# A four-layer graph network: layer 2 normalised with channels on partitions, projection and last layer block by block

**Trace summary.** How to read it: one execution, slowest core, us unless ns; L and a number is a source line. 1 busy time by engine, 2 the same in 40 slices (tenths; PEclk the granted TensorE clock), 3 DMA queues, 4 the chain that set the end, 5 groups by cost and what they waited for, 6 DMA issues and landing times.

```text
span 1531.8 us, 20160 instructions
## 1 busy us (share of the span) xinstructions
PE 1299.3 (85%) x4933; PEld 716.6 (47%) x4984; DVE 1056.0 (69%) x1700; ACT 736.8 (48%) x2407; POOL 667.7 (44%) x710
## 2 busy tenths in 40 slices
PE   2699566643776999999999999889999999995997
PEld 1445222211232666666767676644444444442443
DVE  7625799944997899999999999759221154108237
ACT  2204566532664899999999999813100100101010
POOL 2777777776021877777777777200000000010020
PEclk9799899977998999999999999999999999997999
DMA  9612000000011999999999988731101001000001
GB/s 321 216 60 101 9 13 13 7 8 6 7 56 50 361 310 300 304 299 301 303 309 296 307 298 295 242 123 49 55 0 55 0 0 69 0 0 0 0 14 41
DMA packets 81145, 199.18 MB, mean 130 GB/s; under 512 B 24992, under 2 KB 25248, under 8 KB 80800
## 3 DMA queue, kind: packets, MB, share of 16 engines
q0 software_dynamic: 49088, 151.41, 29.9%
q1 hardware_dynamic: 31968, 46.73, 9.2%
HBM read 182.71 MB, written 15.38 MB: 129 GB/s over the span
## 4 chain that ended last, share of the span: by engine, by line
PE 60%; POOL 16%; DVE 11%; issue 9%; DMA 2%; DVEq 1%; ACT 1%; SPq 0%; POOLq 0%
PE ps L1289 16%; POOL records L402 16%; PE ps L1360 11%; PE ps L1269 10%; PE ps L1375 5%; PE ps L1373 5%; PE ps L1333 4%; PE ps L1347 4%; DVE PR L877 3%; PE ps L1322 2%; DMA records<-PV,row_i 1%; DVE VECw L935 1%; PE ps L1127 1%; PE ps L1256 1%; DVE PV L926 1%
## 5 line engine op out<-in xcount | busy, mean ns | idle before, releaser
L402 POOL DMA_INDIRECT records<-PV,row_i x256 | 266.2, 1040 | 106.8 <-issue 105.2
L1269 PE MATMUL ps<-W,ohT 128*128 x806 | 206.1, 387 | 16.5 <-issue 5.0
L1360 PE MATMUL ps<-CT,Xw 128*128 128x512 f32 x384 | 167.0, 597 | 12.9 <-DVE Xw L761 12.9
L463 POOL TENSOR_TENSOR PR<-ACC 128x512 f32<-128x512 f32 x1 | 1.3, 1267 | 368.1 <-DVE ACC L1051 368.1
L882 DVE TENSOR_REDUCE score<-PR 128x32 f32<-128x2048 f32 x71 | 161.4, 2274 | 0.0
L424 POOL DMA_INDIRECT KV<-kv_table,dst_i x140 | 134.6, 961 | 55.7 <-issue 34.5
L547 ACT ACTIVATE TR<-iota_c,recs 128x128 bf16<-128x128 int16 x284 | 90.7, 390 | 79.0 <-DMA recs<-records 62.8
L1216 PE MATMUL ps<-W,oh_b 128*128 128x512 bf16 x280 | 71.2, 400 | 65.8 <-DVE W L845 65.8
L486 ACT ACTIVATE std<-var_e 128x4 f32<-128x4 f32 (+2 forms) x24 | 4.9, 204 | 246.1 <-DVE var_e L755 246.1
L1360 PEld LDWEIGHTS ps<-CT,Xw 128*128 128x128 f32 x384 | 73.5, 192 | 106.1 <-issue 92.3
L1269 PEld LDWEIGHTS ps<-W,ohT 128*128 128x128 bf16 x852 | 78.1, 98 | 95.6 <-DVE PR L877 21.3
(11 more groups left out here) (234 smaller groups left out, 2501.6 us busy)
## 6 DMA issues: line engine op xcount, KB each, us to landing
W<-weights_t SPq DMA_DIRECT2D x6, 1024.0 KB, 6.6
kv_table<-PR SPq DMA_DIRECT2D x8, 516.0 KB, 2.7
Xw<-in_x SPq DMA_DIRECT2D x2, 2048.0 KB, 9.5
records<-PV,row_i POOLq DMA_INDIRECT x256
weights_t<-ACC SPq DMA_DIRECT2D x3, 1024.0 KB, 5.0
weights_t<-KV SPq DMA_DIRECT2D x3, 1024.0 KB, 5.2
KV<-kv_table,dst_i POOLq DMA_INDIRECT x140, 5.8
W<-in_L_gnn_W SPq DMA_DIRECT2D x1, 2048.0 KB, 14.0
```

The source lines that it names most:

```text
L402: nc.gpsimd.indirect_dma_start(out=records[:, :], out_offset=bass.IndirectOffsetOnAxis(ap=row_i[:, t:t + 1], axis=0), in_=rec_src[:, t, :] ...
L1269: last = mm(ps[:, j, :], ohT[:, g % 2, j, :], Qs[:, s, at, :], start=s == 0, stop=s == 2)
L1360: last = mm(bank, X[:, b, m % KC * P:(m % KC + 1) * P], CT[:, b, cols], start=b == 0, stop=b == NB - 1)
```

**Starting point.**

| What | Value |
|---|---|
| Median of three | 1531.94 us |
| The profiled execution: own time, span | 1533.63 us, 1531.8 us |
| Busy: PE, DVE, ACT, POOL | 85%, 69%, 48%, 44% |
| The aggregation matmuls of layer 1 and of layer 2 (L1360), each | 54.93 us |
| Granted TensorE clock, 1378.7 to 1405.2 us / 1405.2 to 1410 us / 1410 to 1415 us | 0.68 / 0.66 / 1.00 |
| Granted TensorE clock, 1000 to 1013 us / 1013 to 1025 us | 0.78 / 1.00 |

**Task.**

```python
# attention block: out.reshape(L, C) @ Wo + bo, then x + att, LayerNorm, silu(z @ W1 + b1) @ W2 + b2
# layer 2
aggr = summed / jnp.maximum(cnt, 1.0)[:, None]
h = aggr @ W_l.T + b_l + x @ W_r.T
mu = jnp.mean(h, axis=0)
var = jnp.mean(jnp.square(h - mu), axis=0)
h_norm = (h - mu) * jax.lax.rsqrt(var + EPS) * gamma + beta
return jax.nn.relu(h_norm)
# around it
x = _layernorm(x + layer(x), axis=-1)
```

**Patch.**

- Layer 2's h is formed with channels on partitions: for each chunk of 128 channels the weights are stationary, two banks of 512 nodes each. `bn_stats` of VectorE gives mean and variance per partition, a few operations on one column give scale and shift, ScalarE drains the banks with relu, scale and bias, and TensorE transposes the result back to nodes on partitions, where VectorE adds X. Matmuls with ones, centring, squares, GpSimd's sums and a 128x512 reciprocal go.
- The transposes of the attention rows and the projection go block by block, the projection two blocks behind.
- In layers 1 and 3 three or four passes over h become two or three, with the gain ahead of the wait for the standard deviation. Layer 3's output goes by single blocks, layer 2's LayerNorm by sizes 1, 1, 2, 2, 2; each layer's aggregation waits for single blocks.
- Layer 2's three parameter vectors are loaded as columns near the start, not broadcast after the attention.

```diff
-        part("oT", 8, "act")
-        part("wo", 8, "dve")
+        for b in range(NB + OT_LAG):
+            if b < NB:
+                part(f"oT{b}", 1, "act")
+            if b >= OT_LAG:
+                part(f"wo{b - OT_LAG}", 1, "dve")
...
-            return {"out2": [(0, 2), (2, 4), (4, 6), (6, 8)], "out3": [(0, 2), (2, 4), (4, 6), (6, 7), (7, 8)]}.get(
+            return {"out2": [(0, 1), (1, 2), (2, 4), (4, 6), (6, 8)], "out3": [(b, b + 1) for b in range(NB)]}.get(
...
@@ scalar
-            drain_T("oT", TR)
+            drain_block_T("oT", TR)
...
-                    for b in range(NB):
-                        act.wait_ge(centred, b + 1)
-                        nc.scalar.activation(SQ[:, b, :], HR[:, b, :], ACT.Square).then_inc(squared, 1)
-                    act.wait_ge(bn_var, 1)
-                    nc.scalar.activation(PR[:, 512:1024], PR[:, 0:512], ACT.Sqrt).then_inc(bn_std, 1)
+                    for cc in range(KC):
+                        root(cc, cc + 1)
+                        act.wait_ge(bn_coef, cc + 1)
+                        for half in range(2):
+                            drain(first[f"hT{cc}"] + half, hnT[:, 2 * cc + half, :], ACT.Relu,
+                                  bias=bn_shift[:, cc:cc + 1], scale=bn_scale[:, cc:cc + 1])
...
@@ vector
+            def gain(v_g):
+                return lambda b: vec.scalar_tensor_tensor(HR[:, b, :], HR[:, b, :], mv[:, b, 0:1], v_g,
+                                                          ALU.subtract, ALU.mult)
+
+            def scaled_plus(v_add):
+                return lambda b: vec.scalar_tensor_tensor(HR[:, b, :], HR[:, b, :], rstd[:, b:b + 1], v_add(b),
+                                                          ALU.mult, ALU.add)
...
                     take_h(layer, lo, hi, v_bias)
-                    ln_stats(HR, lo, hi)
+                    ln_spread(HR, lo, hi)
...
-                    whole(lo, hi, gain_relu_add(v_g, v_b, relu, [lambda b: ln_apply(HR, HR, b)]))
+                    each(lo, hi, gain(v_g))
+                    ln_scale(lo, hi)
+                    for step in steps:
+                        each(lo, hi, step)
                     finish(lo, hi)
...
+            def batch_stats(cc):
+                bias, g, beta = (bn_in[:, i, cc:cc + 1] for i in range(3))
+                for half in range(2):
+                    n = first[f"hT{cc}"] + half
+                    dve.wait_ge(tile_full, n + 1)
+                    last = vec.bn_stats(stats[:, 2 * cc + half, :], ps[:, n % NBANK, :])
+                link(last)
+                link(vec.bn_aggr(mv[:, cc, :], stats[:, 2 * cc:2 * cc + 2, :].rearrange("p a s -> p (a s)")))
+                var_plus_eps(cc, cc + 1)
+                link(vec.scalar_tensor_tensor(bn_centre[:, cc:cc + 1], mv[:, cc, 0:1], bias, bias, ALU.add, ALU.subtract))
+                ln_scale(cc, cc + 1)
+                link(vec.tensor_tensor(bn_scale[:, cc:cc + 1], rstd[:, cc:cc + 1], g, ALU.mult))
+                link(vec.tensor_scalar(bn_centre[:, cc:cc + 1], bn_centre[:, cc:cc + 1], bn_scale[:, cc:cc + 1], -1.0,
+                                       ALU.mult, ALU.mult))
+                vec.tensor_tensor(bn_shift[:, cc:cc + 1], bn_centre[:, cc:cc + 1], beta, ALU.add).then_inc(bn_coef, 1)
+
+            def add_residual(cc, half):
+                n = first[f"res{cc}"] + half
+                at = slice(half * (NB // 2), (half + 1) * (NB // 2))
+                dve.wait_ge(tile_full, n + 1)
+                vec.tensor_tensor(HR[:, at, cc * P:(cc + 1) * P], ps[:, n % NBANK, :].rearrange("p (j n) -> p j n", n=P),
+                                  X[:, at, cc * P:(cc + 1) * P], ALU.add).then_inc(dve_drained, 1)
+
+            for cc in range(KC):
+                batch_stats(cc)
+                if cc:
+                    for half in range(2):
+                        add_residual(cc - 1, half)
+            add_residual(KC - 1, 0)
+            dve.wait_ge(dve_drained, drains(first[f"res{KC - 1}"]))
             for lo, hi in ln_sizes("out2"):
-                whole(lo, hi, gain_relu_add(PR[:, 0:C], VEC[:, 6, :], True, []))
+                if lo == 1:
+                    add_residual(KC - 1, 1)
+                    dve.wait_ge(dve_drained, drains(first[f"res{KC - 1}"] + 1))
                 finish(lo, hi)
...
@@ tensor
-            transposes("oT", onorm_rows, onorm, 0)
-            pe.wait_ge(ld_wo, 16)
-            for b in range(NB):
-                n = first["wo"] + b
-                pe.wait_ge(act_drained, drains(first["oT"] + KC * (b // 4) + KC - 1))
...
+            for b in range(NB + OT_LAG):
+                if b < NB:
+                    pe.wait_ge(onorm, b + 1)
+                    block_transpose(first[f"oT{b}"], onorm_rows[:, b, :])
+                if b >= OT_LAG:
+                    at = b - OT_LAG
+                    if at == 0:
+                        pe.wait_ge(ld_wo, 16)
+                    n = first[f"wo{at}"]
+                    pe.wait_ge(act_drained, drains(first[f"oT{at}"]))
...
-                for lo in range(0, NB, 2):
-                    pe.wait_ge(x_rows, (layer - 1) * NB + lo + 2)
+                for b in range(NB):
+                    pe.wait_ge(x_rows, (layer - 1) * NB + b + 1)
...
+                for cc in range(KC + 1 if layer == 2 else 0):
+                    for half in range(2 if cc < KC else 0):
+                        n = first[f"hT{cc}"] + half
+                        pe.wait_ge(dve_drained, drains(first["aggT2"] + KC * half + KC - 1))
+                        pe.wait_ge(act_drained, drains(first["xT2"] + KC * half + KC - 1))
+                        bank = free_bank(n)
+                        cols = slice(half * HALF, (half + 1) * HALF)
+                        for k in range(KC):
+                            mm(bank, W[:, wn + k, cc * P:(cc + 1) * P], TR[:, k, cols], start=k == 0, stop=False)
+                        for k in range(KC):
+                            last = mm(bank, W[:, ws + k, cc * P:(cc + 1) * P], XT[:, k, cols], start=False, stop=k == KC - 1)
+                        last.then_inc(tile_full, 1)
+                    for half in range(2 if cc else 0):
+                        pe.wait_ge(act_drained, drains(first[f"hT{cc - 1}"] + half))
+                        n = first[f"res{cc - 1}"] + half
+                        bank = free_bank(n)
+                        for j in range(NB // 2):
+                            last = nc.tensor.transpose(bank[:, j * P:(j + 1) * P],
+                                                       hnT[:, 2 * (cc - 1) + half, j * P:(j + 1) * P], ident[:, :])
+                        last.then_inc(tile_full, 1)
```

More of the change, by code:

```diff
@@ L44 @@
 DVE_SEL = 2
+OT_LAG = 2
 def gnn(nc, x, src, dst, edge_attr_8, Wq, bq, Wk, bk, Wv, bv, Wo, bo, ln1_g, ln1_b, ln2_g, ln2_b,
@@ L88, in gnn @@
         ranks = sb("ranks", [P, NG])
+        bn_in = sb("bn_in", [P, 3, KC])
+        bn_centre = sb("bn_centre", [P, KC])
+        bn_scale = sb("bn_scale", [P, KC])
+        bn_shift = sb("bn_shift", [P, KC])
         order_i = sb("order_i", [1, 5 * NG], i32)
@@ L119, in gnn @@
         XT = KV[:, 0:4096].rearrange("p (k n) -> p k n", k=KC)
-        SQ = KV[:, 4096:8192].rearrange("p (b c) -> p b c", b=NB)
+        hnT = KV[:, 4096:8192].rearrange("p (m n) -> p m n", m=NB)
         ctf = CT[:, :, :].rearrange("p b n -> p (b n)")
@@ L138, in gnn @@
         prod_h = PR[:, 0:2048].rearrange("p (a d) -> p a d", d=D)
-        h_sum = PR[:, 2 * C:3 * C]
         z2 = [PR[:, 0:2048].rearrange("p (b c) -> p b c", c=C), PV[:, 0:2048].rearrange("p (b c) -> p b c", c=C)]
@@ L204, in gnn @@
         ld_l = [sem("ld_l1"), sem("ld_l2"), sem("ld_l3")]
-        ld_x2, ld_vec2, ld_vec3, ld_vec4 = sem("ld_x2"), sem("ld_vec2"), sem("ld_vec3"), sem("ld_vec4")
+        ld_x2, ld_vec2, ld_bn, ld_vec4 = sem("ld_x2"), sem("ld_vec2"), sem("ld_bn"), sem("ld_vec4")
         onorm, z2_rows, x_rows = sem("onorm"), sem("z2_rows"), sem("x_rows")
-        centred, squared, bn_var, bn_std = sem("centred"), sem("squared"), sem("bn_var"), sem("bn_std")
-        pool_pairs, dve_pairs = sem("pool_pairs"), sem("dve_pairs")
+        bn_coef = sem("bn_coef")
         x_biased, q_scaled, mask_made = sem("x_biased"), sem("q_scaled"), sem("mask_made")
-        h_summed = sem("h_summed")
         stored = sem("stored")
@@ L248, in gnn @@
             part(f"xT{layer}", 8, "act")
[L249 to L252, removed]
+            if layer != 2:
+                part(f"h{layer}", 8, "dve")
+                continue
+            for cc in range(KC + 1):
+                if cc < KC:
+                    part(f"hT{cc}", 2, "act")
+                if cc:
+                    part(f"res{cc - 1}", 2, "dve")
         def wt_tile(m):
@@ L298, in _ @@
                 sp.dma_start(W[:, s:s + 4, :], w.rearrange("(k p) c -> p k c", p=P)).then_inc(ld_w, 16)
+            for i, v in enumerate((l2_bl, l2_g, l2_be)):
+                sp.dma_start(bn_in[:, i, :], v.rearrange("(k p) -> p k", p=P),
```

(91 more changed lines are left out.)

**Estimate beforehand.** TensorE was taken to set the time, with its pauses and the tail to be won: 18.3 + 1.0 + 1.9 + 3.4 = 24.6 us, hence 1507.3 us, 8 times in 10 between 1503.5 and 1512.5 us.

**Outcome.** Change in run time: -1.4%.

The changed kernel takes 1511.97 us (median of four, 1507.80 to 1512.89) against 1532.51 us for the kernel before (median of four, 1531.82 to 1534.69): ratio 0.9855, 95% interval 0.9839 to 0.9871. The profiled execution took 1512.3 us, with a span of 1510.5 us, 21.3 us shorter than the span of before. In the changed kernel's numbering, L1385 is the aggregation, L1149 the transposes of X, L1410 and L1412 layer 2's products, L1419 the transposes back, L1398 and L1400 the products of layers 1 and 3.

The account below looks back on a forecast made before the run.

Parts of the forecast that it names:

- Layer 2's term: Between layer 2's last product and the next aggregation: 26.45 us go, 1.75 us of transposes and 6.4 us remain; 18.3 us saved.
- The clock's term: Aggregation behind layer 2: the shorter pause may keep the clock, 54.93 us instead of 56.80; 1 us of 1.9 counted.
- The projection's term: Attention: the first transpose waits for one normalised block instead of four, and VectorE's chain moves as well; 1.9 us saved.
- The last layer's term: End of the last layer: a fused single block takes about 5.5 us on VectorE, under TensorE's 6.87 us; 3.4 us saved.
- The rival: Layer 2: chunk coefficients stall TensorE, ScalarE reloads tables for square root and relu; 39.3 us against 31.8, about 1539; slower 0.03.

**Why the prediction was right, and where its terms were off.**

The prediction said 1507.3 us, faster by 24.6, in four terms: layer 2's pause, the clock behind it, the projection of the attention, the last layer's end. Measured were 1511.97 us at the median, 20.5 us less than before, and 21.3 us between the profiled spans. That lies inside the range of 1503.5 to 1512.5 us, but close to its upper edge: one of the four runs took 1512.89 us. Shifts of some us in a part that the change leaves alone, told below, help to decide on which side of the edge a run falls, so the hit is partly luck.

**The cause.** The main cause of the gain is the shorter pause of TensorE between layer 2's last product and layer 3's aggregation: 6.90 us in place of 26.45. With layer 2 alone put back (its old layout and its work by pairs of blocks together) the pause was 25.13 us and the time 1528.76 us, 16.8 above the changed kernel; as ratios to the kernel before, 0.9971 against 0.9855. With channels on partitions, mean, variance, scale and shift are columns of one element, the normalisation and relu ride on ScalarE's drain of PSUM, and the statistics and drains of three of four chunks run while TensorE forms the next. What is left behind the last product is one `bn_stats` (0.71 us), short operations, one drain (0.79), four transposes (0.82), one addition (0.70) and one block's LayerNorm.

**Layer 2's term**, 18.3 us by a pause of 6.4 us and transposes of 1.75 us ahead of it: 17.8 by trace. The pieces forecast for the pause add up to 6.3 us and not to the 6.4 that the sum used; the pause took 6.90. The drain with its two column operands (one value per partition each) took 0.79 us rather than 0.7, the short operations ahead of it 1.6 rather than 1.4, and the four transposes 0.82 rather than 0.5, in part because the clock was falling (0.66 us with the clock kept at its full level). The Trainium skill, "ScalarE: Activation LUTs", section "What ACT_TABLE_LOAD costs", puts about 93 ns on each column operand of an activation; this trace agrees with it, 0.77 us with two against 0.59 us for a plain copy of the same size.

**The clock's term**, 1.0 us for a shorter pause, is the step that failed: layer 3's aggregation took 56.90 us after and 56.80 before. Shortening the pause from 26.45 to 6.90 us did not keep the clock; of those 6.90 us TensorE worked 2.65, the granted clock fell to 0.50 (the lower level, 1.2 GHz) near 1383.5 us and came back near 1390.4. With 44 extra transposes in the pause, whose results nobody reads, TensorE was busy for 6.97 of 7.10 us, the clock stayed 1.00 (2.4 GHz) and the aggregation took 54.94 us. The Trainium skill, "TensorE: Matmul & The Clock Gate", section "What's actually happening", describes a clock that is low by default and released by activity; the run with the pause filled agrees with that. The price of either pause is thus its length and a further 2 us behind it. The total did not show what the filled pause gives back: 1510.57 us at the median, inside the spread of the changed kernel's runs.

**The projection's term**, 1.9 us: 2.8 us by the traces, from the loop's last update to the feed-forward part, and 2.95 us back when the projection alone was undone (40.95 us against 38.00). The earlier start that was forecast is there: the first transposes begin 2.31 us after that update begins, where they began 4.12 us after it, so 1.8 us. The other 1.0 us had no term. Of it, 0.6 us come from the transposes: 20 of the 32 now stand between products and take 0.44 us for four, where all 32 in a row took 6.21 us; the gain is cut to 0.6 us by a first projection block that ran at the lower clock in part and took 4.14 us instead of 3.44. The last 0.4 us come behind the projection. The gain isn't firm: one trace with the new projection took 40.49 us, since the first block waited for Wo's load and then ran at the lower clock. The prediction did not look at the landing of Wo's load, which used to hide behind the 32 transposes. In the total of the kernel with the projection undone, 1511.98 us, no gain shows.

**The last layer's term**, 3.4 us by a block in 5.5 us on VectorE: 3.24, with 5.64 us for a block. Being shorter than TensorE's 6.87 us, it lets VectorE idle 1.23 us before each of the last two blocks instead of falling behind.

**What no term held.** The edge loop ended 2.4 us later in the profiled run of the changed kernel. Over six traces, of the kernel before, the changed kernel and four variants of it, the loop's last update began between 995.75 and 1000.62 us, with and without the early parameter loads. It is a spread of a part whose computation the change leaves alone. It goes with the moment of a fall of the clock near 476 to 484 us, though 1.08 us of the delay stood ahead of it; its cause stays open. The forecast gain was 24.6 us and the one between the spans 21.3. These 2.4 us and the clock's 1.1 us (1.0 forecast, -0.1 measured) account for that; the errors of the other three terms (-0.5, +0.9, -0.2 us) nearly cancel.

**The rival**, 1539 us if each chunk's coefficients stalled TensorE and ScalarE changed tables for square root and relu: neither happened. TensorE waited for ScalarE once, 2.3 us, and the number of table loads stayed six. The Trainium skill, "ScalarE: Activation LUTs", section "Table sets: the hidden batching unit", says that relu is among the cheap functions in every set; the trace agrees, with square root and relu alternating four times and no load between them.

**What to carry to other kernels.**

When a reduction runs over rows, form the product with that axis along the free dimension: statistics become columns, the affine part and relu ride on the drain, and chunks can be overlapped with the next chunk's matmuls. Price what stays behind the last chunk operation by operation, and count the clock as lost unless TensorE really keeps working: here 6.90 us of pause with TensorE at work for 2.65 of them cost the following matmuls the same 2 us as 26.45 us. When single terms of 2 to 3 us are to be judged in a kernel whose early part varies by up to 5 us from trace to trace, compare stretches between two fixed instructions of the traces, not total times.

**What the runs showed of the hardware.**

A pause of 6.90 us with two short bursts of transposes in it lowered the granted clock as far, and slowed the 54.9 us of matmuls behind it by as much (1.96 us), as a pause of 26.45 us (1.87 us): the granted clock was 0.50 at the end of both. With layer 2 alone put back, a pause of 25.13 us cost 1.66 us (56.59 us). A fused VectorE pass with a column and a tensor operand took 0.75 us in the last blocks of layer 3, where the unfused passes took 0.69 (two tensors) and 0.54 us (two columns): three passes of 1.92 us became two of 1.50, less than the count of passes promises. GpSimd was idle beside these last blocks. While it added its eight tiles at the start of layer 3's outputs (1454.46 to 1465.86 us), the four fused passes that ran beside it took 1.25 to 1.44 us each; VectorE's plain addition from PSUM at 1461.74 us, in the same stretch, took its usual 0.68. It cost the kernel nothing here, as these blocks are not on the path that sets the time.
